# Typed sweeps of a graph kernel: running sums held in one PSUM bank, kept and scaled by ScalarE, and four buffers of weighted rows

**Trace summary.** How to read it: one execution, slowest core, us unless ns; L and a number is a source line. 1 busy time by engine, 2 the same in 40 slices (tenths; PEclk the granted TensorE clock), 3 DMA queues, 4 the chain that set the end, 5 groups by cost and what they waited for, 6 DMA issues and landing times. The chain is left out here.

```text
span 7321.7 us, 115062 instructions
## 1 busy us (share of the span) xinstructions
PE 5500.4 (75%) x25450; PEld 4304.8 (59%) x25451; DVE 4844.2 (66%) x13284; ACT 2775.6 (38%) x9159; POOL 3691.2 (50%) x3856
## 2 busy tenths in 40 slices
PE   2788377769997488856777896777987777867775
PEld 1566366647776366645555685555775555734465
DVE  7666267746776566646999657998559997833313
ACT  0111166635665255523444234443334443300025
POOL 0577277726664177714666105665016663367730
PEclk9999999979999577777889998998999998966678
DMA  1000244445555155626677326776227775023330
GB/s 31 3 3 3 39 155 151 153 82 175 172 176 125 60 159 158 149 79 196 218 218 219 81 70 209 227 225 184 69 94 232 228 228 147 15 82 105 105 57 18
DMA packets 453631, 933.98 MB, mean 128 GB/s; under 512 B 109900, under 2 KB 207110, under 8 KB 453126
## 3 DMA queue, kind: packets, MB, share of 16 engines
q0 software_dynamic: 209536, 582.56, 29.5%
q1 hardware_dynamic: 239520, 346.64, 14.2%
q10 hardware_dynamic: 4326, 2.03, 0.1%
HBM read 789.17 MB, written 141.76 MB: 127 GB/s over the span
## 5 line engine op out<-in xcount | busy, mean ns | idle before, releaser
L1099 PE MATMUL bank<-arena,onehots 128*128 128x264 f32 (+3 forms) x6496 | 2025.3, 443 | 230.1 <-DMA arena<-tab_l,slot_src 114.2
L1055 PE MATMUL bank<-arena,spreads 128*128 x5568 | 1491.9, 377 | 600.6 <-DVE raw L1269 345.8
L1015 POOL DMA_INDIRECT arena<-tab_l,slot_typed x1392 | 1318.0, 947 | 736.4 <-issue 302.1
L1099 PEld LDWEIGHTS bank<-arena,onehots 128*128 128x128 f32 x6496 | 1320.6, 223 | 602.8 <-issue 207.7
L1055 PEld LDWEIGHTS bank<-arena,spreads 128*128 128x128 f32 x5568 | 1038.4, 212 | 980.2 <-issue 854.6
L1015 POOL DMA_INDIRECT arena<-tab_l,slot_src x928 | 885.2, 954 | 475.3 <-issue 259.3
L871 ACT ACTIVATE onehots<-iota_row,slot_loc 128x128 f32<-128x128 f32 x1856 | 641.0, 392 | 959.2 <-PE bank L1099 938.6
L1286 DVE TENSOR_TENSOR acc<-acc,bank 128x264 f32 (+3 forms) x1624 | 655.1, 403 | 508.8 <-PE bank L1099 499.8
L1189 DVE TENSOR_TENSOR arena<-arena,bank 128x512 f32<-128x512 f32 x928 | 631.1, 680 | 187.0 <-ACT stats L1137 80.0
L1015 POOL DMA_INDIRECT arena<-tab_l0b,slot_src x464 | 467.8, 1008 | 349.5 <-POOLq L1503 110.8
L1015 POOL DMA_INDIRECT arena<-tab_l0a,slot_src x464 | 456.7, 984 | 273.8 <-POOLq L1503 121.3
(11 more groups left out here) (376 smaller groups left out, 8098.5 us busy)
## 6 DMA issues: line engine op xcount, KB each, us to landing
spreads<-spread_dram SPq DMA_DIRECT2D x580, 256.0 KB
tab_l<-arena SPq DMA_DIRECT2D x150, 384.0 KB, 3.3
spread_dram<-spreads SPq DMA_DIRECT2D x116, 256.0 KB
onehot_dram<-onehots SPq DMA_DIRECT2D x58, 512.0 KB, 3.3
onehots<-onehot_dram SPq DMA_DIRECT2D x58, 512.0 KB, 4.2
arena<-tab_l,slot_typed POOLq DMA_INDIRECT x1392
arena<-tab_l,slot_src POOLq DMA_INDIRECT x928
arena<-tab_l0a,slot_src POOLq DMA_INDIRECT x464
```

Of the source, the lines that this page charges most:

```text
L1015: pool.indirect_dma_start(out=rows_sb[:, a, t, half:half + width], out_offset=None, in_=table[:, :], in_offset=bass.IndirectOffsetOnAxis(a ...
L1055: mm = pe.matmul(z[x.k % 2][:, t, 0:cw], spreads[:, x.k, t * P:t * P + P], qtab[:, block_no[w], 0:cw], start=True, stop=not gatv2)
L1099: mm = pe.matmul(sums[x.k % 2], onehots[:, x.a, GT * x.k + t, :], rhs, start=t == 0, stop=t == GT - 1)
```

**Timings so far.**

- time, median of 3 (lowest to highest): 7328.29 us (7314.07 to 7330.47)
- profiled execution: time, span: 7323.48 us, 7321.7 us
- granted TensorE clock, mean of the span: 0.878 of full speed
- busy over the span: PE, VectorE, ScalarE, GpSimd: 75%, 66%, 38%, 50%
- first and last start of the typed sweeps' multiplication (L1206, x696): 3379.7 us, 6140.7 us

**Reference program.**

```python
for l in range(L):                     # L = 3
    Q = _typed_transform(xh, W_Q[l], node_type)
    K = _typed_transform(xh, W_K[l], node_type)
    V = _typed_transform(xh, W_V[l], node_type)
    kt = _typed_transform(K[src], W_E[l], edge_type)
    scores = jnp.sum(Q[dst] * kt, axis=-1) / scale * mu[l].T[edge_type]
    m = jnp.maximum(jax.ops.segment_max(scores, dst, num_segments=N), -1000000000.0)
    e = jnp.exp(scores - m[dst])
    s = jax.ops.segment_sum(e, dst, num_segments=N)
    w = e / (s[dst] + 1e-10)
    agg = jax.ops.segment_sum(V[src] * w[..., None], dst, num_segments=N)
```

**Patch.** In the typed sweeps alone, the sums of a block run on in one PSUM bank (`running`). After each group's matmuls ScalarE copies the bank into `acc` at the group's block, then multiplies the bank in place by 1 or 0: 1 where the next group has the same block, 0 where it has another. The next group's matmuls wait for that. VectorE rescales the bank, once a batch and ahead of the weighing, where it rescaled `acc` before; the addition on VectorE is gone. The weighted rows have four buffers in place of two.

```diff
+                    link(dve.memset(goes_on[:, :], 0.0))
+                    link(dve.tensor_tensor(goes_on[:, 1:GRP], block_f[:, 1:GRP], block_f[:, 0:GRP - 1], ALU.is_equal))
...
+        weighted_ring = [weighted[:, 0, :, :], weighted[:, 1, :, :],
+                         arena[:, 24704:25248].rearrange("p (t c) -> p t c", t=GT),
+                         vecs[:, 0:2 * 272].rearrange("p (t c) -> p t c", t=GT)]
...
+            held = hgt
+            ring = 4 if held else 2
+            running = PS[4][:, 0:wc]
...
+            def rescaled_sums(dve, av):
+                dve.tensor_tensor(av.rearrange("p (h c) -> p h c", h=H), av.rearrange("p (h c) -> p h c", h=H),
+                                  rescale[:, H:2 * H].unsqueeze(2).to_broadcast([P, H, wc // H]), ALU.mult)\
+                   .then_inc(S["rescaled"].sem, 1)
...
-                            if needed(x.g - 1):
+                            if held:
+                                if needed(x.g):
+                                    pe.wait_ge(S["added_up"].sem, S["added_up"].at(x.g))
+                                if x.k == 0:
+                                    pe.wait_ge(S["rescaled"].sem, S["rescaled"].at(x.batch + 1))
+                            elif needed(x.g - 1):
                                 pe.wait_ge(S["added_up"].sem, S["added_up"].at(x.g - 1))
...
+                                    mm = pe.matmul(running, onehots[:, x.a, GT * x.k + t, :], rhs, start=False,
+                                                   stop=t == GT - 1, skip_group_check=True)
...
+                        x = Group(i, w, LAG["keep"])
+                        if x.there and held:
+
+                            act.wait_ge(S["summed"].sem, S["summed"].at(x.g + 1))
+                            op = act.activation(acc[:, block_no[w], 0:wc], running, ACT.Copy)
+                            if not (isinstance(i, int) and x.g == NB * BG - 1):
+                                op = act.activation(running, running, ACT.Copy, scale=goes_on[:, ds(x.g + 1, 1)])
+                            op.then_inc(S["added_up"].sem, 1)
                         x = Group(i, w, LAG["turn"])
...
-                            if needed(x.g - 1):
-                                act.wait_ge(S["summed"].sem, S["summed"].at(x.g - 1))
-                            wt = lane_split(weighted[:, x.k % 2, :, 0:wc], wc // H)
+                            if needed(x.g - ring + 1):
+                                act.wait_ge(S["summed"].sem, S["summed"].at(x.g - ring + 1))
+                            wt = lane_split(weighted_ring[x.k % ring][:, :, 0:wc], wc // H)
...
+                    if held:
+                        dve.memset(running, 0.0)
...
+                        x = Group(i, w, LAG["add_up"])
+                        if x.there and held and x.k == 0:
+                            dve.wait_ge(S["scale_made"].sem, S["scale_made"].at(x.batch + 1))
+                            if needed(x.g):
+                                dve.wait_ge(S["added_up"].sem, S["added_up"].at(x.g))
+                            rescaled_sums(dve, running)
                         xw = Group(i, w, LAG["weigh"])
                         if xw.there and w_dve and xw.k > 0:
                             weigh(xw)
...
-                        if x.there:
+                        if x.there and not held:
```

More of the change, by code:

```diff
@@ L101, in gnn_kernel @@
         tile_border = sb("tile_border", [P, NB * 33], BF16)
+        goes_on = sb("goes_on", [P, NB * BG])
         straddle = sb("straddle", [P, NB])
@@ L107, in gnn_kernel @@
         acc = sb("acc", [P, NT, 272])
-        arena = sb("arena", [P, 24704])
+        arena = sb("arena", [P, 25248])
         ROW = 2 * D + 2
@@ L820, in gnn_kernel @@
         att = sb("att", [P, 2 * D])
+        vecs = sb("vecs", [P, 4 * D])
         names = ("oh_made", "oh_turned", "spread_made", "target_spread", "activated", "multiplied_rows", "raw_made",
@@ L1094, in slot_fn @@
                                 pe.wait_ge(S["denominator_made"].sem, S["denominator_made"].at(x.g + 1))
-                            if needed(x.g - 1):
+                            if held:
[4 more added lines that the diff above has]
+                            elif needed(x.g - 1):
                                 pe.wait_ge(S["added_up"].sem, S["added_up"].at(x.g - 1))
                             for t in range(GT):
-                                rhs = rows_sb[:, x.a, GT * x.k + t, 0:wc] if gin else weighted[:, x.k % 2, t, 0:wc]
-                                mm = pe.matmul(sums[x.k % 2], onehots[:, x.a, GT * x.k + t, :], rhs,
-                                               start=t == 0, stop=t == GT - 1)
+                                rhs = rows_sb[:, x.a, GT * x.k + t, 0:wc] if gin else weighted_ring[x.k % ring][:, t, 0:wc]
+                                if held:
+                                    mm = pe.matmul(running, onehots[:, x.a, GT * x.k + t, :], rhs, start=False,
+                                                   stop=t == GT - 1, skip_group_check=True)
+                                else:
+                                    mm = pe.matmul(sums[x.k % 2], onehots[:, x.a, GT * x.k + t, :], rhs,
+                                                   start=t == 0, stop=t == GT - 1)
                             mm.then_inc(S["summed"].sem, 1)
@@ L1106, in _ @@
                 def _(act):
+                    block_no = None
                     def slot_fn(i, w):
+                        nonlocal block_no
+                        if held and w == 0 and not (isinstance(i, int) and G16 * i < LAG["keep"]):
+                            block_no = next_blocks(mybir.EngineType.Activation, 0, G16 * i - LAG["keep"], G16)
+                        x = Group(i, w, LAG["keep"])
[5 more added lines that the diff above has]
+                            op.then_inc(S["added_up"].sem, 1)
                         x = Group(i, w, LAG["turn"])
@@ L1183, in weigh @@
                         dve.wait_ge(S["powers_kept"].sem, S["powers_kept"].at(x.batch + 1))
-                        if needed(x.g - 1):
-                            dve.wait_ge(S["summed"].sem, S["summed"].at(x.g - 1))
-                        wt = lane_split(weighted[:, x.k % 2, :, 0:wc], wc // H)
+                        if needed(x.g - ring + 1):
+                            dve.wait_ge(S["summed"].sem, S["summed"].at(x.g - ring + 1))
+                        wt = lane_split(weighted_ring[x.k % ring][:, :, 0:wc], wc // H)
                         src = rows_sb[:, x.a, GT * x.k:GT * x.k + GT, v0:v0 + H * C]
@@ L1269, in slot_fn @@
                             dve.tensor_reduce(r, lane_split(pr, C), AX, ALU.add).then_inc(S["raw_made"].sem, 1)
-                        if w % (BG if gin else G16) == 0 and not (isinstance(i, int) and G16 * i + w < LAG["keep"]):
+                        if w % (BG if gin else G16) == 0 and not held and not (isinstance(i, int) and G16 * i + w < LAG["keep"]):
                             block_no = next_blocks(mybir.EngineType.DVE, 0, G16 * i + w - LAG["keep"], BG if gin else G16)
                         x = Group(i, w, LAG["keep"])
-                        if x.there:
+                        if x.there and not held:
                             if needed(x.g):
@@ L1279, in slot_fn @@
                                 dve.wait_ge(S["scale_made"].sem, S["scale_made"].at(x.batch + 1))
[L1280 to L1283, removed]
+                                rescaled_sums(dve, av)
                                 dve.wait_ge(S["rescaled"].sem, S["rescaled"].at(x.batch + 1))
+                        if x.there and not held:
                             dve.wait_ge(S["summed"].sem, S["summed"].at(x.g + 1))
@@ L1377, in gnn_kernel @@
         tmp = arena[:, 14080:14080 + 2 * D].rearrange("p (a c) -> p a c", a=2)
-        vecs = sb("vecs", [P, 4 * D])
         cols = sb("cols", [P, 32])
```

**Outcome.** New time over old: 0.9959, so close to no change.

| | before | after |
|---|---|---|
| time, median (lowest to highest) | 7315.22 us (7310.51 to 7330.47), 8 runs | 7287.62 us (7284.40 to 7292.94), 8 runs |
| profiled execution: time, span | 7323.48 us, 7321.7 us | 7284.52 us, 7282.7 us |
| granted TensorE clock, mean of the span | 0.878 | 0.88 |
| busy over the span: PE, VectorE, ScalarE, GpSimd | 75%, 66%, 38%, 50% | 75%, 63%, 44%, 51% |

The ratio of the times is 0.9959, with a 95% interval of 0.9948 to 0.9970: about 30 us faster (the two medians differ by 27.6 us), less than half of the 68 us forecast, inside the stated range.

What follows compares the result with a forecast made beforehand. The prediction took VectorE as fullest engine of the typed sweeps, 91.70 us busy of 100; of 3.4 us freed in a batch some 0.8 us is gained, 87 x 0.8 = 70 us, giving 7260 us, range 7130 to 7375.

Steps and rivals of the forecast that it cites:

- the sum of 0.8 us a batch over 87 batches, 70 us: Typed sweeps: some 0.8 us gained on the path in each of 87 batches, 70 us in all.
- the very loop that makes them long: Each group's sum waits for two ScalarE operations behind the sum before: about 2.15 us, as long as an unburdened group takes.
- 3.4 us freed in a batch: VectorE in the typed sweeps: eight additions into acc of 0.42 us each go away, 3.4 us a batch.
- VectorE's relief: Typed sweeps, 696 groups: the addition into acc, 0.42 us a group, goes; 290 us if VectorE's time alone counted.
- ScalarE's added time: Typed sweeps: two reads of 264 columns, priced from a 256-column operation at 0.417 us, add some 0.8 us a group.
- ScalarE would still fit: Typed sweeps: ScalarE holds about 2.1 us a group, where a group takes near 3.0 us.
- The wait for the powers: Once a batch the weighing waits for powers ScalarE copies behind its one-hots; copy and scaling lengthen this by about 0.8 us.
- The rescaling: Inside VectorE's queue, now waiting for ScalarE: another half microsecond or so a batch, part returned by its old slot.
- GpSimd's issues at over 2.5 us a group: Typed sweeps: two gather issues of 0.946 us each, gaps of about 0.3, hold the pace above 2.5 us a group.

**Why the prediction was right in direction and more than double in size.**

In this part a sweep's steady part runs from its first multiplication of gathered rows to its last, and its end from there to the next stage of the kernel.

**The main cause of the outcome.** VectorE was the fullest engine of the typed sweeps, and taking the addition from it, with four buffers to run ahead in, shortened the three steady parts from 2017.6 to 1941.2 us, by 76.4 us. At the end of each sweep the same change turned two overlapping banks into one serial loop and cost 45.9 us (74.7 to 120.6 us in three sweeps). What is left, 30.5 us in the profiled executions, agrees with the measured ratio 0.9959 (0.9948 to 0.9970), about 30 us. That the ends are the price was shown by a run that kept the old two banks for the last two of 29 batches: 7241.95 us, ratio 0.9889, with the steady parts at 1938.2 us and the ends at 68.0 us.

**The step that failed: the sum of 0.8 us a batch over 87 batches, 70 us.** It fits the steady part by itself (76.4 / 87 = 0.88 us a batch), but it took all 87 batches for steady ones and had no term for the ends. The forecast had the very loop that makes them long, the sum, two ScalarE operations and two handovers, about 2.15 us a group, and judged it to be no longer than a group takes anyway. That is so only while other work fills the time. Behind the last gather there is none: before the change a group took 1.2 us in the last stretch of a sweep, after it 3.11 us. The loop itself would be 2.14 us; the other 0.97 us is the granted clock, 0.50 there, at which four matmuls of 264 columns take 2.10 us, where they take 1.13 us at full clock.

That the steady part came out so near is in part luck. Against 3.4 us freed in a batch the forecast named a wait of 0.8 us and a rescaling of 0.5 us, which leaves 2.1 us, and it gave no figure for the step from there to 0.8. Measured were 225.4 / 87 = 2.59 us of relief and 149.0 / 87 = 1.71 us of new idle time of VectorE.

**VectorE's relief: 0.42 us a group was the wrong size.** Its busy time in the steady parts fell by 225.4 us, and 654 additions had stood there: 0.34 us each, not 0.42. The 0.42 us is the mean duration of one instruction, and neighbours on VectorE overlap by about 0.08 us, so that what an instruction adds to the stream is the distance from its start to the next start (0.34 us in the kernel before: an addition at 3717.03, the next instruction at 3717.37).

**ScalarE's added time: 0.8 us forecast, 0.65 measured.** The two operations take 388 and 451 ns, and from the start of the copy to the start of what follows the scaling there are 0.65 us. That ScalarE would still fit held: 1296.0 us busy in 1941.2 us.

**The wait for the powers: 0.8 us longer a batch forecast.** In the second sweep the wait ahead of the weighing grew from 19.2 to 57.5 us, 1.3 us for each of 29 batches. The place was right, the size too small. The Trainium skill ("PSUM — Partial Sum Buffer", section "Engine vs sequencer instructions") calls ScalarE's queue strictly first in, first out; the trace agrees: the powers at 3716.42 stand behind copy, scaling and one-hots that started at 3714.73, though TensorE had turned them by about 3713.5. But it was not a wait that one could simply take away: with the powers copied ahead of the sums this wait fell to nothing, and in the second sweep 31.7 us appeared ahead of the rescaling, so that only 19.5 us of three steady parts were gained.

**The rescaling: half a microsecond a batch forecast, hidden.** In the change VectorE waited 0.2 us in the whole second sweep for it, because it was late already from the powers. The forecast counted both in full; they stand in one another's shadow.

**GpSimd's issues at over 2.5 us a group.** That floor was not reached: a steady group took 1941.2 / 693 = 2.80 us after the change, and 2.76 us with the scaling left out. VectorE's waits for gathers were 6.2 us in the second sweep.

**The four buffers.** The forecast had no term for them. Alone they are worth little (ratio 0.9986), but the change with two buffers is no faster than the kernel before (1.0008, 0.9998 to 1.0018): with four, VectorE runs at 1.80 us a slot ahead of sums that pass every 2.14 us. The direction of the forecast rested on a part that it did not count.

**What stays open.** VectorE still idles 307.1 us of the steady parts. With the powers copied ahead of the sums the steady parts were 19.5 us shorter, and with the scaling left out 31.5 us; each left most of the waits, the first in another place. Which single link, if any, holds the turn of a batch was not settled. Nor was the share of the clock in the first sweep, where it was 0.88 before and 0.93 after.

**What to carry to other kernels.**

A pipeline's end is a stage of its own: when a change puts two steps in series that used to alternate between two buffers, price it where nothing else runs, once for each time that the pipeline drains, and keep the old form there if that is the faster one. Work moved off the fullest engine pays only as far as that engine can run ahead of the engine that took it over; the buffers between them are part of the change and not an extra. And a wait that is taken away is worth its time only after the next wait in its shadow has been found.

**What the runs showed of the hardware.**

TensorE's granted clock fell in the ends of both kernels, and came back only where two banks were in turn. In the kernel before, it was 1.00 from 4053 to 4065 us in the first sweep. TensorE stood idle for 1.61 us ahead of the sum at 4063.55 us and for 2.21 us ahead of its next matmul at 4066.89, and from 4068 to 4074 us the clock was 0.50, the lower of its two levels (1.2 GHz of 2.4). From 4077 us to the end at 4089 it was 1.00 again. Just before it rose, TensorE began twelve matmuls in a row:

```profile
4073.70 4.56 PE L1099 MATMUL bank<-arena,onehots 128*128 128x264 f32 x12
```

After the change it was 1.00 from 4014 to 4023 us and 0.50 from 4026 us on; in between TensorE stood idle for 1.95 us ahead of its matmul at 4025.33. From 4035 us each sum's four matmuls are followed by a wait of 1.01 us or more for ScalarE or the rescaling, and the clock did not rise for as long as that went on, to the end at 4063 us. With the scaling left out, the clock in the ends was still 0.55; with the old two banks for the last two batches it was 0.77 to 0.85. The Trainium skill ("TensorE: Matmul & The Clock Gate", section "Loop structure matters more than you think") says that whether matmuls stay at the full clock is determined by the loop nest; these ends agree, at 2.10 us for four matmuls instead of 1.13 us.
